# Layer 0 experts: gate and up with stationary weights, loaded per tile

**Profile.** The page is one execution under the profiler, slowest core; times in us unless marked ns, Lnnn a source line. Parts: engine busy times, 40 slices in busy tenths (PEclk is TensorE's granted clock), DMA queues, the critical chain, the costliest instruction groups (busy, mean ns, idle before and its releaser), DMA issues. The chain is left out here.

```text
span 2041.2 us, 26257 instructions
## 1 busy us (share of the span) xinstructions
PE 1574.5 (77%) x4872; PEld 810.2 (40%) x4873; DVE 1293.3 (63%) x2292; ACT 1021.6 (50%) x1673; POOL 1160.3 (57%) x1147
## 2 busy tenths in 40 slices
PE   5678777777777899999943577777777777199993
PEld 2222222222247456666621222222222247066662
DVE  5799999999986111111135899999999985111102
ACT  4777777777752223322314577777777762021111
POOL 2699999999951610000036699999999961400004
PEclk7799999999985899999976799999999995599996
DMA  5877777777776531111127577777777753213323
GB/s 145 188 170 175 173 173 170 179 179 176 174 210 202 168 126 46 46 44 44 46 70 191 135 174 179 179 178 175 175 174 174 172 113 102 64 59 118 117 68 101
DMA packets 104669, 283.12 MB, mean 139 GB/s; under 512 B 19740, under 2 KB 78188, under 8 KB 93772
## 3 DMA queue, kind: packets, MB, share of 16 engines
q1 hardware_dynamic: 93752, 262.62, 52.4%
q0 software_dynamic: 8192, 17.71, 2.8%
q10 hardware_dynamic: 2688, 2.36, 0.4%
HBM read 225.80 MB, written 56.82 MB: 138 GB/s over the span
## 5 line engine op out<-in xcount | busy, mean ns | idle before, releaser
L715 POOL TENSOR_TENSOR mamba_dbu<-mamba_rep 128x462 f32<-128x462 f32 x640 | 676.9, 1084 | 32.7 <-DMA mamba_rep<-dt_rows 28.8
L529 PE MATMUL mamba_ysum<-mamba_hc,all_sel 128*128 128x462 f32 x800 | 423.2, 612 | 236.3 <-DVE mamba_hc L817 235.6
L643 ACT ACTIVATE mamba_state<-mamba_rep,all_m_acol 128x462 f32<-128x462 f32 x640 | 388.8, 638 | 231.9 <-DVE mamba_last L832 230.9
L835 DVE TENSOR_TENSOR_SCAN mamba_state<-mamba_state,mamba_carry,mamba_dbu 128x462 f32<-128x462 f32 x400 | 454.2, 1172 | 7.3 <-ACT mamba_state L643 7.3
L529 PEld LDWEIGHTS mamba_ysum<-mamba_hc,all_sel 128*128 128x128 f32 x800 | 127.0, 193 | 517.4 <-DVE mamba_hc L817 500.1
L710 POOL TENSOR_TENSOR mamba_hcp<-mamba_last,mamba_rep 128x462 f32<-128x462 f32 x240 | 266.8, 1112 | 42.9 <-DVE mamba_last L832 35.1
L832 DVE TENSOR_TENSOR_SCAN mamba_last<-mamba_state,mamba_last,mamba_dbu 128x462 f32<-128x462 f32 x240 | 279.7, 1165 | 13.1 <-POOL mamba_dbu L715 6.1
L1287 DVE TENSOR_TENSOR experts_h<-experts_sg,experts_up 128x512 f32<-128x512 f32 x62 | 42.7, 688 | 326.7 <-PE experts_up L1182 326.7
L817 DVE TENSOR_TENSOR mamba_hc<-mamba_state,mamba_rep 128x462 f32<-128x462 f32 x400 | 247.5, 621 | 0.0
L524 PE MATMUL mamba_ysum<-mamba_hcp,all_sel 128*128 128x462 f32 x480 | 238.9, 580 | 0.0
L680 POOL MEMSET mamba_mhalf<- 96x3 f32 x2 | 0.2, 100 | 317.5 <-POOLq L1521 317.5
(11 more groups left out here) (175 smaller groups left out, 2167.6 us busy)
## 6 DMA issues: line engine op xcount, KB each, us to landing
mamba_rep<-bc_rows SPq DMA_DIRECT2D x168, 462.0 KB, 7.3
mamba_rep<-dt_rows SPq DMA_DIRECT2D x168, 462.0 KB, 7.9
dt_rows<-mamba_dd SPq DMA_DIRECT2D x168, 115.5 KB, 7.5
weights_w<-in_L_w_dram SPq DMA_DIRECT2D x16, 1024.0 KB, 8.8
mamba_xs<-seq_scratch SPq DMA_DIRECT2D x92, 116.0 KB, 9.2
experts_xs<-slot_rows SPq DMA_DIRECT2D x62, 128.0 KB, 2.0
expert_rows<-experts_eo SPq DMA_DIRECT2D x62, 128.0 KB, 1.7
slot_rows<-setup_zero SPq DMA_DIRECT2D x11, 512.0 KB, 5.0
```

Source lines behind the costliest of these rows:

```text
L529: nc.tensor.matmul(ysum[:, 0:TC], sel[:, i // NM, :], hc[:, n % HCD, :], start=False, stop=end).then_inc(hc_summed, 1)
L643: nc.scalar.activation(state[:, STATE_BANK[i], 0:TC], rep[:, par * REP_ROWS + i // NM, :], ACT.Exp, scale=m["acol"][:, i:i + 1]).then_inc( ...
L715: pool.tensor_tensor(dbu[:, i % 4, :], rep[:, first + NG + i // NM, :], rep[:, first + 2 * NG + i % NM, :], ALU.mult).then_inc(dbu_ready, 1)
L835: nc.vector.tensor_tensor_scan(bank, bank, dbu[:, i % 4, :], carry[:, i:i + 1], ALU.mult, ALU.add).then_inc(scan_done, 1)
```

**Starting point.**

- time, median of 3: 2043.67 us
- the profiled execution: 2042.86 us, its span 2041.2 us
- busy over the span: TensorE 77%, VectorE 63%, ScalarE 50%, GpSimd 57%
- 900 to 1000 us, in the tiles: TensorE busy 100.00 us, granted clock 1.00 (2.4 GHz), DMA share 0.15, 46 GB/s
- 720 to 760 us: TensorE busy 37.89 us, DMA share 0.39, 131 GB/s
- 700 to 720 us: TensorE busy 18.63 us, DMA share 0.68, 211 GB/s
- 690 to 700 us: TensorE busy 9.37 us, DMA share 0.84, 288 GB/s
- loads of x (experts_xs), 128 KB each: 2.0 us from issue to landing
- SyncE waiting for finished tiles (L1130): 284.0 us over 62 waits

**Computes.**

```python
xf = x.reshape(-1, C)
logits = xf @ router_w.T
top_vals, top_idx = jax.lax.top_k(logits, TOP_K)
top_w = jax.nn.softmax(top_vals, axis=-1)
comb = jnp.sum(jax.nn.one_hot(top_idx, N_EXPERTS, dtype=xf.dtype) * top_w[..., None], axis=1)
out = jnp.zeros_like(xf)
for e in range(N_EXPERTS):
    h = jax.nn.silu(xf @ w_gate[e]) * (xf @ w_up[e])
    out = out + comb[:, e:e + 1] * (h @ w_down[e])
out = out + jax.nn.silu(xf @ sg) * (xf @ su) @ sd
```

**Patch.** Gate and up weights are no longer kept for all experts. SyncE loads those of a tile's owner, gate and up apart (512 KB each), into one of two buffers before the tile, from an input that the host has laid out by partition. In `widen` the weights are the stationary operand, in blocks of 128 columns, and the turned x of 128 columns moves, so that gate, up and h come out already turned; `turn_h`, its copy on ScalarE and their buffers go. The down weights of all nine experts are loaded ahead. GpSimd starts its scatter once four tiles are done.

```diff
@@ -1068,24 +1068,22 @@
 def weights0(nc, a, g, ctx):
 
     sb, ps, sem = memory(nc, ctx, "weights0", g["used"])
-    w = {"gu": sb("wgu", [P, NE + 1, 2, 2, F0]),
-         "d": sb("wd", [P, NE + 1, FC0, C]),
-         "shared_loaded": sem("shared_loaded"), "routed_loaded": sem("routed_loaded")}
-
-    def load(sp, e, w_g, w_u, w_d, done):
-        for which, src in ((0, w_g), (1, w_u)):
-            sp.dma_start(w["gu"][:, e, which, :, :], src.rearrange("(k p) f -> p k f", p=P)).then_inc(done, 16)
-        sp.dma_start(w["d"][:, e, :, :], w_d.rearrange("(f p) c -> p f c", p=P)).then_inc(done, 16)
-
-    def load_routed(sp, e):
-        load(sp, e, a["L0_wg"][e], a["L0_wu"][e], a["L0_wd"][e], w["routed_loaded"])
+    w = {"gu": sb("wgu", [P, 2, 2, 2, F0]), "d": sb("wd", [P, NE + 1, FC0, C]),
+         "loaded": [[sem(f"{n}_loaded{par}") for par in range(2)] for n in ("gate", "up")], "down_loaded": sem("down_loaded")}
+
+    def load(sp, e, which, par):
+        sp.dma_start(w["gu"][:, par, which, :, :].rearrange("p k f -> p (k f)"),
+                     a["L0_gu"][bass.ds(e, 1), :, which, :].rearrange("o p f -> (o p) f")).then_inc(w["loaded"][which][par], 16)
 
     def prefetch(sp):
-        load(sp, NE, a["L0_sg"], a["L0_su"], a["L0_sd"], w["shared_loaded"])
-        for e in range(AHEAD):
-            load_routed(sp, e)
-
-    w["load_routed"] = load_routed
+        for par in range(2):
+            for which in range(2):
+                load(sp, NE, which, par)
+        sp.dma_start(w["d"][:, NE, :, :], a["L0_sd"].rearrange("(f p) c -> p f c", p=P)).then_inc(w["down_loaded"], 16)
+        for e in range(NE):
+            sp.dma_start(w["d"][:, e, :, :], a["L0_wd"][e].rearrange("(f p) c -> p f c", p=P)).then_inc(w["down_loaded"], 16)
+
+    w["load"] = load
     return w, prefetch
 
 
@@ -1097,16 +1095,16 @@
         sb, ps, sem = memory(nc, ctx, "experts0", g["used"])
         ident, wgu, wd = g["ident"], w["gu"], w["d"]
         xs, xT = sb("xs", [P, 2, C]), sb("xT", [P, 2, C])
-        sg, h, hT, eo = sb("sg", [P, 2, F0]), sb("h", [P, 2, F0]), sb("hT", [P, 2, F0]), sb("eo", [P, 2, C])
+        sg, h, eo = sb("sg", [P, 2, F0]), sb("h", [P, 2, F0]), sb("eo", [P, 2, C])
         tp, gate, up = ps("tp", [P, BANK]), ps("gate", [P, 2, BANK]), ps("up", [P, 2, BANK])
-        htp, down = ps("htp", [P, BANK]), ps("down", [P, 2, BANK])
+        down = ps("down", [P, 2, BANK])
         sent = sem("sent")
         x_loaded, stored = [sem("x_loaded0"), sem("x_loaded1")], [sem("stored0"), sem("stored1")]
         turned, xT_ready, gate_done, up_done = sem("turned"), sem("xT_ready"), sem("gate_done"), sem("up_done")
-        sg_ready, h_ready, h_turned, hT_ready = sem("sg_ready"), sem("h_ready"), sem("h_turned"), sem("hT_ready")
+        sg_ready, h_ready = sem("sg_ready"), sem("h_ready")
         down_done, eo_ready = sem("down_done"), sem("eo_ready")
         block = ctx.enter_context(nc.Block())
-        TILES, LOADS = STILES + RTILES, 3
+        TILES, INSIDE = STILES + RTILES, 4
 
         def tile(i, off):
 
@@ -1114,6 +1112,7 @@
 
         @block.gpsimd
         def _(pool):
+            pool.wait_ge(eo_ready, START + INSIDE)
             scatter(nc, pool, g, TOPK[0], sent)
 
         @block.sync
@@ -1129,35 +1128,49 @@
                 sp.wait_ge(eo_ready, START + n + 1)
                 sp.dma_start(g["eo"][bass.ds(n * P, P), :], eo[:, par, :]).then_inc(stored[par], 16)
 
+            def load_weights(t):
+                n, par, _ = t
+                e = sp.value_load(g["owner"][0:1, bass.ds(n, 1)], min_val=0, max_val=NE)
+                sp.wait_ge(gate_done, n - 1)
+                w["load"](sp, e, 0, par)
+                sp.wait_ge(up_done, n - 1)
+                w["load"](sp, e, 1, par)
+
             def two_tiles(i):
                 load_x(tile(i, 1))
+                load_weights(tile(i, 0))
                 store(tile(i - 1, 0))
                 load_x(tile(i, 2))
+                load_weights(tile(i, 1))
                 store(tile(i - 1, 1))
 
             for off in range(3):
                 load_x(tile(0, off))
-            for i in range(1, NE - AHEAD + 1):
+            with sp.Fori(1, STILES // 2 - 1) as i:
                 two_tiles(i)
-                w["load_routed"](sp, AHEAD + i - 1)
-            with sp.Fori(NE - AHEAD + 1, STILES // 2 - 1) as i:
-                two_tiles(i)
-            load_x(tile(STILES // 2 - 1, 1))
-            store(tile(STILES // 2 - 2, 0))
+            before = STILES // 2 - 1
+            load_x(tile(before, 1))
+            load_weights(tile(before, 0))
+            store(tile(before - 1, 0))
             sp.wait_ge(sent, 16 * NT * TOPK[0])
-            load_x(tile(STILES // 2, 0))
-            store(tile(STILES // 2 - 2, 1))
+            load_x(tile(before, 2))
+            load_weights(tile(before, 1))
+            store(tile(before - 1, 1))
             with sp.Fori(STILES // 2, TILES // 2 - 1) as i:
                 two_tiles(i)
-            load_x(tile(TILES // 2 - 1, 1))
-            for off in range(-2, 2):
-                store(tile(TILES // 2 - 1, off))
+            last = TILES // 2 - 1
+            load_x(tile(last, 1))
+            load_weights(tile(last, 0))
+            store(tile(last, -2))
+            load_weights(tile(last, 1))
+            for off in range(-1, 2):
+                store(tile(last, off))
             for par in range(2):
                 sp.wait_ge(stored[par], 16 * (TILES // 2))
 
         @block.tensor
         def _(pe):
-            for s in (turned, h_turned, down_done):
+            for s in (turned, down_done):
                 pe.sem_inc(s, START)
 
             def owner(t):
@@ -1173,61 +1186,50 @@
 
             def widen(t, between):
 
-                n, par, _ = t
-                e = owner(t)
+                n, par, m = t
                 pe.wait_ge(xT_ready, START + n + 1)
                 pe.wait_ge(h_ready, START + n - 1)
                 for which, bank, done in ((0, gate, gate_done), (1, up, up_done)):
-                    for k in range(2):
-                        mm = nc.tensor.matmul(bank[:, par, :], xT[:, par, k * P:(k + 1) * P],
-                                              wgu[:, bass.ds(e, 1), which, k, :], start=(k == 0), stop=(k == 1))
+                    pe.wait_ge(w["loaded"][which][par], 16 * (m + 1))
+                    for f in range(FC0):
+                        own = slice(f * P, (f + 1) * P)
+                        for k in range(2):
+                            mm = nc.tensor.matmul(bank[:, par, own], wgu[:, par, which, k, own], xT[:, par, k * P:(k + 1) * P],
+                                                  start=(k == 0), stop=(k == 1), skip_group_check=True)
                     mm.then_inc(done, 1)
                     if which == 0:
                         between()
 
-            def turn_h(t):
-                n, par, _ = t
-                pe.wait_ge(h_ready, START + n + 1)
-                pe.wait_ge(hT_ready, START + n)
-                for f in range(FC0):
-                    mm = nc.tensor.transpose(htp[:, f * P:(f + 1) * P], h[:, par, f * P:(f + 1) * P], ident[:, :])
-                mm.then_inc(h_turned, 1)
-
             def narrow(t):
                 n, par, _ = t
                 e = owner(t)
-                pe.wait_ge(hT_ready, START + n + 1)
+                pe.wait_ge(h_ready, START + n + 1)
                 pe.wait_ge(eo_ready, START + n - 1)
                 for f in range(FC0):
-                    mm = nc.tensor.matmul(down[:, par, 0:C], hT[:, par, f * P:(f + 1) * P],
+                    mm = nc.tensor.matmul(down[:, par, 0:C], h[:, par, f * P:(f + 1) * P],
                                           wd[:, bass.ds(e, 1), f, :], start=(f == 0), stop=(f == FC0 - 1))
                 mm.then_inc(down_done, 1)
 
             def two_tiles(i):
                 for off in (1, 2):
-                    def turns():
-                        turn_h(tile(i, off - 1))
-                        turn(tile(i, off + 1))
-                    widen(tile(i, off), turns)
+                    widen(tile(i, off), lambda: turn(tile(i, off + 1)))
                     narrow(tile(i, off - 1))
 
-            pe.wait_ge(w["shared_loaded"], 16 * LOADS)
+            pe.wait_ge(w["down_loaded"], 16 * (NE + 1))
             turn(tile(0, 0))
             widen(tile(0, 0), lambda: turn(tile(0, 1)))
             with pe.Fori(0, STILES // 2 - 1) as i:
                 two_tiles(i)
-            pe.wait_ge(w["routed_loaded"], 16 * LOADS * NE)
             with pe.Fori(STILES // 2 - 1, TILES // 2 - 1) as i:
                 two_tiles(i)
             last = TILES // 2 - 1
-            widen(tile(last, 1), lambda: turn_h(tile(last, 0)))
+            widen(tile(last, 1), lambda: None)
             narrow(tile(last, 0))
-            turn_h(tile(last, 1))
             narrow(tile(last, 1))
 
         @block.scalar
         def _(act):
-            for s in (xT_ready, hT_ready, eo_ready):
```

(17 more changed lines are left out.)

**Forecast.** TensorE was taken to set the pace at 5.82 us a tile, then a two-tile load chain at 5.7 us: 7 us saved, about 4 us back, about 7 us lost, so 4 us faster: 2040 us, range 2014 to 2068.

**After the run.** Run time went up by 1.4%.

The changed kernel takes 2071.83 us (median of six runs, 2068.06 to 2074.54) against 2043.75 us for the kernel before, run beside it (2041.81 to 2044.42). The ratio is 1.0137 with a 95% interval of 1.0124 to 1.0150: slower by 28 us, outside the range that was given, and on the other side.

A forecast was written before the change was run, and what follows sets the result against it.

The forecast's parts named there:

- the turns of h: On TensorE in each tile: the four turns of h are removed, saving 0.43 us of 5.82 us.
- the short passes: Gate and up on TensorE: passes of 128 columns need 0.107 us each, loads hidden; each half stays near 1.75 us.
- About 4 us: At the first tiles: the loads of four experts no longer collide with them, about 4 us back.
- the chain: Narrow stage's end to arrival of gate's weights, spanning two tiles: 6.0 us against 5.4, so a tile takes 5.7 us.
- the term for the chain's length: Per-tile weight loads: 2.7 us until SyncE issues them, 3.3 us for 0.5 MB to land, 6.0 us after the narrow stage.
- The strongest way to a slower end: Weight loads landing in nearer 5 us: chain 7.6 us, a tile 6.5 us, kernel about 2080 us; chance of slower 0.35.
- Some 7 us: GpSimd's 48 scattered writes meet the weight loads for some ten tiles: about 7 us lost.

**Why the prediction was wrong.**

**The main cause.** The loads of gate and up weights are issued too late. SyncE issues in the order of its program, and the change puts the weights of tile n+1 behind the store of tile n-2, which waits for that tile's narrow stage (the product with the down weights) and for ScalarE's copy of its result. In the pair of tiles from 900.50 us the weights were asked for 2.92 us after the narrow stage and took 3.92 us to be usable, 6.84 us together (6.94 on average over the 18 tiles that stand between 830 and 1055 us), while TensorE wanted them after 5.52 us. So every second tile stood for 1.3 us; the pair took 12.44 us, 6.22 a tile, against 5.82 before. While GpSimd's scatter ran beside the loads, every tile stood, and a tile took 7.34 us. Over the whole stage the late loads cost 51.8 us: about 16 us in the nine tiles from 704 to 770 us, around the scatter, about 33 us in the 46 tiles behind them (6.24 us each, where a tile without waits takes 5.52), and the rest in the first and last ones. The rest of the change saved 24.9 us (369.7 us for the stage before, 344.8 with the per-tile loads left out): 62 x 0.30 = 18.6 us of matmul work, and some 6 us of waits at the stage's start and of the last turn at its end. The difference, 26.9 us, is the measured 28 us but for 1 to 2 us outside the stage. The proof is the run that only issued each store one step later, with the same bytes and the same arithmetic: 2021.59 us against 2071.83 us. That is as fast as the run without any loads per tile (2020.63 us), and 1.1% below the kernel before.

**What was right.** The prediction said that the turns of h fall away and that the short passes cost about as much as the long ones, since weight loads hide behind the pass before. A tile without waits takes 5.52 us; 5.39 was forecast. The 32 short passes of a tile take 3.57 us and the eight long ones took 3.44. So a short pass takes 0.112 us where 0.107 was computed, and 32 of them give up 0.13 us of the 0.43 saved by the turns. About 4 us were to come back because the loads of four experts no longer meet the first tiles: the kernel before has four waits for x there, 4.1 us together, and the changed kernel none. The Trainium skill ("TensorE: Matmul & The Clock Gate", section "LDWEIGHTS (loading the stationary operand)") gives columns / 1.2 ns for a weight load and says that rows do not count. For 128 columns that makes an estimate of 107 ns, and the trace agrees: its weight loads grow by 0.85 ns a column, and the passes that need one each come every 112 ns.

It also named the chain, in the right form: where the chain from the end of a narrow stage to the weights' arrival is longer than a tile's own work, the tile time is the mean of the two. With the measured lengths this gives (6.84 + 5.52) / 2 = 6.18 us; the trace has 6.22. The run with these loads and the former passes of 512 columns bears it out from the other side: 19 us more work made it 11.6 us longer, where half, 9 us, would have shown had the chain not grown too (to 7.04 us on average, from 6.94).

**The step that failed** is the term for the chain's length. The prediction let gate's weights arrive 6.0 us after the end of a narrow stage; they arrived after 6.84. The mechanism was right and the term too small, in two pieces. The time from the end of the narrow stage to the issue was put at 2.7 us; it was 2.92 us on the tiles that waited and 2.58 on those between, since a load of x stands 0.9 us behind a store across a loop's end and the weight loads stand 1.2 us behind that (902.18 to 903.42). And 3.3 us was taken for the landing of 512 KB, between 2.0 us for 128 KB and 8.8 us for 1 MB, although a straight line between these two gives 4.9 us; it was 3.92 us for gate's weights in that pair (4.0 on average over the 18), and 4.5 us is the median of all such loads. The kernel before already held better rows that were not consulted, the loads of 512 KB behind its first tiles (KB each, median us from issue to landing):

```profile
weights_wgu<-in_L_wg_dram SPq DMA_DIRECT2D x4, 512.0 KB, 4.1
weights_wgu<-in_L_wu_dram SPq DMA_DIRECT2D x4, 512.0 KB, 5.4
```

Near a balance such an error is decisive: (6.84 - 6.0) / 2 x 62 = 26 us, and 0.13 / 2 x 62 = 4 us from the passes. These 30 us, an estimate that takes all 62 tiles to be like that pair, are nearly all of the miss of 32 us (2071.83 against 2040). The Trainium skill ("DMA: Bandwidth & Descriptors", section "Anatomy of one DMA — SWDGE (gpsimd) path") fits 2.0 us plus the bytes at 436 GB/s, for loads issued by GpSimd. An estimate by that fit is 3.2 us for 512 KB; here, issued by SyncE beside other traffic, 3.9 to 4.6 us were measured away from the scatter, and the measurement decides.

**The strongest way to a slower end** was named as a landing nearer 5 us, because the loads share the engines with rows of x and with the scatter, a tile of 6.5 us and a kernel of 2080 us. That is the way it came out, with a median of 4.5 us, a tile of 6.24 us and 2072 us. The 2080 us are not what its own terms give: 62 x (6.5 - 5.82) is 42 us more, and with 4 us back and 7 us lost the sum is 2089 us.

**The scatter.** Some 7 us were put down for GpSimd's 48 scattered writes meeting the loads. They ran from 704.5 to 763 us. From 704.17 to 755.55 us seven tiles took 7.34 us each, 1.1 us more than the later ones, about 8 us in all. The weight loads issued from 704 to 762 us took 6.2 us to land (median), those from 770 to 1060 us 4.5 us. But the scatter is no cost of its own: with the loads issued earlier TensorE was busy for all 40 us from 720 to 760 us, though the DMA engines were busy for 0.99 of them. That GpSimd waits for four tiles changed nothing (2070.86 us without the wait).

**What to carry to other kernels.**

A load that streams through two buffers needs its whole time, from the event that lets it be issued to its landing, within the slack that the buffers give. Write down which instruction stands ahead of it in its queue: here a store that waited for a result held back weights whose buffer had been free since before that narrow stage (free at 898.77, asked for at 903.42). "Issue the DMA early" is a rule of the Trainium skill too ("DMA: Bandwidth & Descriptors", section "Rules for kernel authors"), and the run with the stores moved back shows its price here, 50 us. When a sum comes out near the balance between two such terms, take their durations from rows of the same size and shape, and let the range span the side on which the wait grows.

**What the runs showed of the hardware.**

TensorE's clock dipped once among the waits. After the longest stand of the changed kernel, 2.3 us before a gate stage at 755.55 us, itself the last of a row of stands of 0.9 to 2.2 us, the granted clock fell from full (2.4 GHz) and came back within the next 6 us: from 757 to 759 us it reads 0.50 (1.2 GHz), and from 761 us 1.00 again.

```profile
720.00:755.00 35.00, 27.33 (x199) 24.60 (x197) 3.44 (x5) 6.27 (x15) 26.15 (x30) 1.00 0.85 263
755.00:763.00 8.00, 7.45 (x45) 7.27 (x45) 0.69 (x1) 0.89 (x3) 6.17 (x7) 0.79 0.82 264
763.00:790.00 27.00, 24.58 (x189) 23.12 (x188) 2.75 (x4) 5.65 (x14) 0.20 (x1) 1.00 0.63 203
```

(Columns as in the stretches above; 0.79 is the mean of a stretch with part of it at the lower level, 1.2 GHz.) Gate, the turn of x and up took 761.05 - 755.55 = 5.50 us there against 911.21 - 907.34 = 3.87 us behind a later stand: 1.6 us more, a small part of the 51.8. From 763 to 1068 us, with 25 stands of at most 1.5 us, the granted clock is 1.00 again. That the row of stands brought the clock down is an inference from the order of events; no run isolates it. With the loads issued earlier the stretch from 720 to 760 us shows 1.00; with GpSimd's wait taken away, where the longest stand was 2.1 us, it is 1.00 from 680 to 1068 us.

TensorE ran unhindered while the DMA engines moved 324 GB/s at a busy share of 0.99; a high DMA share is no sign of a loss by itself, as long as every load has time to land. Conversely, 10 of 100 us were lost at a share of 0.62. Loads of 512 KB took 4.5 us at 207 GB/s and 4.6 us at 237 GB/s.

float32 passes of 128 columns with a new weight block each ran at 112 ns a pass at full clock (2.4 GHz), only 4% over a quarter of the pass of 512 columns: 1.78 us against 1.72 us for the same product.
